# Last mixture of experts: rows sorted by expert through DRAM, one expert per tile of 128 rows

**Profiler page.** How to read it: one execution, slowest core, us unless ns; L and a number is a source line. 1 busy time by engine, 2 the same in 40 slices (tenths; PEclk the granted TensorE clock), 3 DMA queues, 4 the chain that set the end, 5 groups by cost and what they waited for, 6 DMA issues and landing times.

```text
span 932.7 us, 18754 instructions
## 1 busy us (share of the span) xinstructions
PE 783.2 (84%) x5994; PEld 502.8 (54%) x5994; DVE 738.6 (79%) x2255; ACT 474.9 (51%) x739; POOL 242.4 (26%) x262
## 2 busy tenths in 40 slices
PE   4387756576898888886998698899899999999997
PEld 3255522233554554553565154667576776776775
DVE  6988899999787979799777677587567777777666
ACT  1133312212355454644353145644788888887884
POOL 3799998920044444444000000000000000000000
PEclk9787768788599999999799577999899999999999
DMA  4322222200000000000000000000000000000000
GB/s 135 85 68 69 76 69 67 61 0 0 1 1 1 0 0 0 0 1 1 1 0 1 1 0 1 1 1 1 1 2 1 11 0 0 11 0 0 13 2 12
DMA packets 15544, 16.15 MB, mean 17 GB/s; under 512 B 3455, under 2 KB 14859, under 8 KB 15500
## 3 DMA queue, kind: packets, MB, share of 16 engines
q1 hardware_dynamic: 15500, 15.61, 5.8%
HBM read 14.56 MB, written 1.05 MB: 17 GB/s over the span
## 4 chain that ended last, share of the span: by engine, by line
PE 41%; issue 18%; DVE 16%; POOL 8%; POOLq 7%; ACT 7%; DVEq 1%; DMA 0%; SPq 0%; ACTq 0%
PE pb L601 8%; PE pb L603 8%; PE pb L602 8%; POOLq L310 7%; POOL WH L309 4%; DVE o L1302 3%; PE pb L991 3%; PE pb L671 3%; PE pb L690 2%; DVE big L1550 2%; POOL WL L311 2%; PE pb L1009 2%; PE pb L681 2%; ACT hh L508 1%; DVE xn L1108 1%
## 5 line engine op out<-in xcount | busy, mean ns | idle before, releaser
L601 PE MATMUL pb<-WH,hh 128*128 (+2 forms) x1120 | 212.1, 232 | 40.3 <-POOL hl L326 22.0
L602 PE MATMUL pb<-WH,hl 128*128 (+2 forms) x1120 | 211.3, 232 | 0.0
L603 PE MATMUL pb<-WL,hh 128*128 (+2 forms) x1120 | 210.9, 231 | 0.0
L1617 DVE TENSOR_TENSOR hl<-big,hh 128x1024 f16<-128x1024 f32 x96 | 117.2, 1224 | 70.8 <-ACT hh L508 69.0
L601 PEld LDWEIGHTS pb<-WH,hh 128*128 128x128 f16 x1120 | 110.7, 99 | 75.3 <-issue 24.4
L601 PE MATMUL pb<-xh,WH 128*128 (+1 forms) x344 | 133.7, 389 | 19.7 <-DVE xl L1277 17.1
L504 ACT ACTIVATE big<-pb,col 128x512 f32<-128x512 f32 x192 | 126.1, 687 | 38.8 <-PE pb L603 38.5
L602 PE MATMUL pb<-xh,WL 128*128 (+1 forms) x344 | 133.5, 388 | 0.0
L603 PE MATMUL pb<-xl,WH 128*128 (+1 forms) x344 | 133.2, 387 | 0.0
L326 POOL TENSOR_TENSOR hl<-big,hh 128x512 f16<-128x512 f32 x72 | 83.5, 1181 | 167.3 <-ACT hh L473 167.3
L602 PEld LDWEIGHTS pb<-WH,hl 128*128 128x128 f16 x1120 | 110.8, 99 | 14.1 <-issue 4.2
(11 more groups left out here) (203 smaller groups left out, 1369.3 us busy)
## 6 DMA issues: line engine op xcount, KB each, us to landing
raw<-moe_w SPq DMA_DIRECT2D x56, 192.0 KB, 2.4
out<-X SPq DMA_DIRECT2D x4, 256.0 KB, 2.3
X<-x SPq DMA_DIRECT2D x1, 768.0 KB, 9.6
aw<-attw SPq DMA_DIRECT2D x1, 704.0 KB, 8.1
mw<-mlp_w SPq DMA_DIRECT2D x1, 512.0 KB, 3.7
ctxT<-ctx SPq DMA_DIRECT2D x1, 256.0 KB, 2.7
aw<-attw SPq DMA_DIRECT2D x1, 256.0 KB, 2.9
X<-x SPq DMA_DIRECT2D x1, 256.0 KB, 3.8
```

The costliest lines, as they stand in the source:

```text
L601: mm(dst, sh, mh, start=start, stop=False)
L602: mm(dst, sl, mh, start=False, stop=False)
L603: return mm(dst, sh, ml, start=False, stop=stop)
L1617: ins = tt(hl[:, j, at, :], big[:, j, at, :], hh[:, j, at, :], ALU.subtract)
```

**Starting point.**

| what | value |
|---|---|
| time, median of 3 runs | 931.57 us (930.46 to 931.89) |
| span of the profiled execution | 932.7 us |
| mean granted TensorE clock | 0.899 of full speed |
| TensorE busy, share of the span | 84% |
| VectorE, ScalarE, GpSimd busy | 79%, 51%, 26% |
| 660 to 920 us: TensorE / VectorE / ScalarE / GpSimd busy | 256.5 / 188.2 / 217.1 / 0 us of 260 |
| 660 to 920 us: granted clock, DMA | 1.00, 4 GB/s |
| whole span: DMA | 16.15 MB, mean 17 GB/s |

**Computes.**

```python
def _L3_ffn_ref(x, Wg, Wup, bup, Wdown, bdown):
    E, K = 12, 3
    gate_logits = jnp.einsum('bsd,de->bse', x, Wg)
    topw, sel = jax.lax.top_k(gate_logits, K)
    topw = jax.nn.softmax(topw.astype(jnp.float32), axis=-1).astype(x.dtype)
    cw = jnp.einsum('bsk,bske->bse', topw, jax.nn.one_hot(sel, E, dtype=x.dtype))
    h = jax.nn.gelu(jnp.einsum('bsd,edh->ebsh', x, Wup) + bup[:, None, None, :], approximate=False)
    y = jnp.einsum('ebsh,ehd->ebsd', h, Wdown) + bdown[:, None, None, :]
    return jnp.einsum('bse,ebsd->bsd', cw, y)
...
    x = x + _L3_ffn_ref(_layernorm(x, axis=-1), L3_ffn_Wg, L3_ffn_Wup, L3_ffn_bup, L3_ffn_Wdown, L3_ffn_bdown)
    return x
```

**Patch.** The last mixture is rewritten. Each half of the tokens (two batches, 8 tiles of 128) is handled alone. VectorE finds the three experts of each token; matmuls with a triangular and a full matrix of ones count the tokens ahead of it with the same expert, and so give each of its three rows a place in a DRAM array, sorted by expert (1,024 places an expert). GpSimd writes the rows there (24 indirect DMAs a half, 128 rows of 512 bytes each). VectorE works out which expert and place each of 35 jobs has (24 full tiles and up to 11 more for the experts' remainders). Per job SyncE loads 128 rows, TensorE turns them, multiplies them with the weights of one expert, found through registers, and the result is stored to DRAM at the same place. GpSimd gathers three rows for each token (24 indirect DMAs a half), and VectorE adds them, weighted. Both biases become small matmuls. The DRAM arrays are filled with zeros ahead of it (four arrays of 7 MB, on SyncE's queue behind the weights). The loops over experts are gone; the jobs are unrolled. Routing and slots of all four batches stand on VectorE's queue ahead of the first job's split.

```diff
+TOP3 = 3
+HALF = 2
+HTILES = HALF * TILES
+SLOTS = HALF * SEQ
+EXTRA = E3 - 1
+JOBS = HTILES * TOP3 + EXTRA
+GROUP = 4
+ROWS3 = E3 * SLOTS + EXTRA * P
...
 # SyncE
+            for h in range(HALVES):
+                sp.dma_start(xs_d[h].rearrange("(p r) d -> p r d", p=P),
+                             bcast(zeros[:, :], 1, ROWS3 // P)).then_inc(ld["zero"], 16)
+                sp.dma_start(ys_d[h].rearrange("(p r) d -> p r d", p=P),
+                             bcast(zeros[:, :].bitcast(F32), 1, ROWS3 // P)).then_inc(ld["zero"], 16)
+            def load_rows(n):
+                h, g = divmod(n, GROUPS)
+                if g == 0:
+                    sp.wait_ge(sent[h], 16 * HTILES * TOP3)
+                    sp.wait_ge(s["map"], h + 1)
+                if n >= 4:
+                    sp.wait_ge(s["xs_mm"], n - 3)
+                for j in range(g * GROUP, min(JOBS, (g + 1) * GROUP)):
+                    at = sp.value_load(job_row[0:1, PLACES * h + j:PLACES * h + j + 1], min_val=0, max_val=ROWS3 - P)
+                    sp.dma_start(xsort[:, n % 4, j % GROUP, :], xs_d[h][bass.ds(at, P), :])\
+                        .then_inc(xs_ld[n % 4], 16)
...
+                    sp.wait_ge(s["y"], i + 1)
+                    sp.dma_start(ys_d[h][bass.ds(at, P), :], y_out[:, i % 4, :]).then_inc(ys_st[i % 4], 16)
...
 # GpSimd
+            pool.wait_ge(ld["zero"], 32 * HALVES)
+            for b in range(BATCHES):
+                h = b // HALF
+                pool.wait_ge(s["xh"], b + 1)
+                pool.wait_ge(s["xl"], b + 1)
+                pool.wait_ge(s["slot"], b + 1)
+                for t in range(TILES):
+                    for k in range(TOP3):
+                        at = bass.IndirectOffsetOnAxis(ap=slot3[:, TILES * b + t, k:k + 1], axis=0)
+                        pool.indirect_dma_start(xs_d[h], at, rows16[h][:, TILES * (b % HALF) + t, :], None)\
+                            .then_inc(sent[h], 16)
+            for h in range(HALVES):
+                for i in range(4):
+                    pool.wait_ge(ys_st[i], 16 * len(range(i, JOBS * (h + 1), 4)))
+                if h:
+                    pool.wait_ge(s["x"], HALF)
+                for t in range(HTILES):
+                    for k in range(TOP3):
+                        at = bass.IndirectOffsetOnAxis(ap=slot3[:, HTILES * h + t, k:k + 1], axis=0)
+                        pool.indirect_dma_start(fetched[TOP3 * t + k], None, ys_d[h], at).then_inc(got[t // TILES], 16)
...
 # ScalarE
+                def hidden(i):
+                    act.wait_ge(s["up"], i + 1)
+                    if i >= 2:
+                        act.wait_ge(s["split"], i - 1)
+                    A_(h_full[i % 2], pb[i % 2][:, :], ACT.Gelu, scale=1.0 / WSCALE).then_inc(s["act"], 1)
+                    if i % 2 == 0:
+                        act.wait_ge(s["act"], i + 1)
+                        if i >= 2:
+                            act.wait_ge(s["down"], i - 1)
+                        A_(h_hi[i % 2], h_full[i % 2], ACT.Copy).then_inc(s["hh"], 1)
...
 # TensorE
+                def up(i, n, at):
+                    if i >= 2:
+                        pe.wait_ge(s["act"], i - 1)
+                    bank = pb[i % 2]
+                    x0 = 2 * P * (i % JOBS % GROUP)
+                    mm(bank[:, :], bup16[:, :], bcast(pickup[:, bass.ds(at // P, 4)], 2, P), start=True, stop=False)
                     for c in range(4):
-                        if guard:
-                            pe.wait_ge(s["act"], 4 * g - 3 + c)
-                        pairs(pb[c][:, :], wpair(W_UP + e * 512 + c * P),
-                              (xh[:, b, :], xl[:, b, :]), True, True).then_inc(s["up"], 1)
+                        ins = pairs(bank[:, c * P:(c + 1) * P], wpair(W_UP + at + c * P),
+                                    (xsT[n % 2][:, x0:x0 + P], xsT[n % 2][:, x0 + P:x0 + 2 * P]), False, c == 3)
+                    ins.then_inc(s["up"], 1)
+                def down(i, at):
+                    pe.wait_ge(s["split"], i + 1)
+                    if i >= 2:
+                        pe.wait_ge(s["y"], i - 1)
+                    dst = pb[2 + i % 2][:, 0:P]
+                    flat = pickdn[:, :, :].rearrange("p e c -> p (e c)")
+                    mm(dst, flat[:, bass.ds(at // P, 1)].to_broadcast([LO_DOWN + E3, P]), bd16[:, :],
+                       start=True, stop=False)
+                    for c in range(4):
+                        tok = slice(c * P, (c + 1) * P)
+                        ins = pairs(dst, (h_hi[i % 2][:, tok], h_lo[i % 2][:, tok]),
+                                    wpair(W_DOWN3 + at + c * P), False, c == 3)
                     ins.then_inc(s["down"], 1)
...
+                for b in range(1, BATCHES):
+                    turn_normal("f3", b)
+                    first_product("f3", b)
+                    count(b)
+                for h in range(HALVES):
+                    pe.wait_ge(s["map"], h + 1)
+                    for g in range(GROUPS):
+                        n = GROUPS * h + g
+                        pe.wait_ge(s["xsT"], n + 1)
+                        _, ats = nc.values_load_multi_w_load_instructions(
+                            job_w[0:1, PLACES * h + GROUP * g:PLACES * h + GROUP * (g + 1)],
+                            engines=(mybir.EngineType.PE,), min_val=0, max_val=(E3 - 1) * 512)
+                        for j in range(GROUP * g, min(JOBS, GROUP * (g + 1))):
+                            i, at = JOBS * h + j, ats[j % GROUP]
+                            up(i, n, at)
+                            if j % GROUP == 1 and n + 1 < HALVES * GROUPS:
+                                turn(n + 1)
+                            late.append((i, at))
+                            if len(late) > 2:
+                                down(*late.pop(0))
...
 # VectorE
+                weigh3(0)
+                slots3(0)
+                for b in range(1, BATCHES):
+                    prep("f3", b, *range(15))
+                    norm_free("f3", b - 1)
+                    prep("f3", b, 15, 16)
+                    low_rows(b)
+                    route3(b)
+                    weigh3(b)
+                    slots3(b)
+                    if b % HALF == HALF - 1:
+                        map3(b // HALF)
+                    if b == HALF - 1:
+                        biases3()
+                dve.wait_ge(s["gate"], BATCHES)
+                for i in range(HALVES * JOBS):
+                    split(i)
+                    if i >= 2:
+                        result(i - 2)
+                    at = i - JOBS - 22
+                    if 0 <= at < 2 * TOP3 * HALF and at % 2 == 0:
+                        combine(at // 2 // TOP3, at // 2 % TOP3)
+                result(HALVES * JOBS - 2)
+                result(HALVES * JOBS - 1)
+                for b in range(HALF, BATCHES):
+                    for k in range(TOP3):
+                        combine(b, k)
...
```

More of the change, by code:

```diff
@@ L78 @@
 LN_COUNT = 16
+TOP3 = 3
+HALF = 2
+HTILES = HALF * TILES
+SLOTS = HALF * SEQ
+HALVES = BATCHES // HALF
+EXTRA = E3 - 1
+JOBS = HTILES * TOP3 + EXTRA
+GROUP = 4
+GROUPS = -(-JOBS // GROUP)
+PLACES = GROUP * GROUPS
+ROWS3 = E3 * SLOTS + EXTRA * P
+LO_UP, LO_DOWN = 64, 32
 class Chain:
@@ L125, in build @@
         wr = sb("wr", [P, E0 + E1 + E3])
-        raw = [sb(f"raw{i}", [P, PIECE]) for i in range(2)]
-        scaled = [sb(f"scaled{i}", [P, PIECE]) for i in range(2)]
+        raws = sb("raws", [P, 2, PIECE])
+        raw = [raws[:, i, :] for i in range(2)]
+        scaleds = sb("scaleds", [P, 2, PIECE])
+        scaled = [scaleds[:, i, :] for i in range(2)]
         scale64 = sb("scale64", [P, 1])
@@ L190, in build @@
         qsum = sb("qsum", [P, 2])
+        zeros = sb("zeros", [P, 2 * P], F16)
+        ident16 = sb("ident16", [P, P], F16)
+        bup16 = sb("bup16", [LO_UP + 4 * E3, P], F16)
+        pickup = sb("pickup", [LO_UP + 4 * E3, 4 * E3], F16)
+        bd16 = sb("bd16", [LO_DOWN + E3, P], F16)
+        pickdn = sb("pickdn", [LO_DOWN + E3, E3, 4], F16)
+        mask3 = sb("mask3", [P, HTILES, E3], F16)
+        gate3 = sb("gate3", [P, NTILES, TOP3])
+        slot3 = sb("slot3", [P, NTILES, TOP3], U32)
@@ new lines, in build @@
+        work = scaleds[:, :, :].rearrange("p a b -> p (a b)")
+        chosen = work[:, 0:144].rearrange("p (t k e) -> p t k e", k=TOP3, e=E3)
+        placed = work[:, 144:288].rearrange("p (t k e) -> p t k e", k=TOP3, e=E3)
+        place3 = work[:, 288:336].rearrange("p (t e) -> p t e", e=E3)
+        slotf = work[:, 336:348].rearrange("p (t k) -> p t k", k=TOP3)
+        exp3 = work[:, 348:360].rearrange("p (t k) -> p t k", k=TOP3)
+        base3 = work[:, 360:372]
+        steps8 = work[0:1, 372:380]
@@ new lines, in build @@
+        upto = work[0:1, 380:524].rearrange("p (e f) -> p e f", f=E3)
+        jobs = work[0:1, 524:524 + PLACES]
+        tilesof = work[0:1, 560:572]
+        cumul = work[0:1, 572:584]
+        job_e = work[0:1, 584:584 + PLACES]
```

(213 more changed lines are left out.)

182 lines of the change are left out of this document (84 added, 98 removed).

**After the run.** The edit cost 1.9% of the run time.

The changed kernel takes 949.0 us (median of 4 runs, 947.67 to 950.13) against 931.06 us before: the ratio is 1.0189, with a 95% interval from 1.0174 to 1.0204. It is slower by about 18 us. The profiled execution took 947.67 us, and its span is 945.4 us.

The account below looks back on a forecast made before the run. TensorE was taken to bound the last mixture before the change. After it: first tile at about 719 us, 70 tiles at 2.1 us (147 us) to 866, then a 42 us tail: 908 us, between 868 and 960.

Parts of the forecast that it names:

- TensorE bounded the last mixture before: Last mixture, from 656.8 us: TensorE is the bound, working 256.5 of 260 us on all 12 experts for every token.
- The work of a job on TensorE: Work per tile of 128 rows: TensorE 1.7 us in all, beside 1.2 us on ScalarE and 1 us on VectorE.
- 2.1 us a job: Tiles of the last mixture: chain and register loads not entirely hidden, 2.1 us each, 147 us for 70.
- The allowance of 0.4 us: Per tile: time above TensorE's 1.7 us, giving 2.1, for the up-to-down chain and register loads not entirely hidden.
- The head: Ahead of the tiles, from 656.8 us: VectorE finishes routing all four batches, first tile at about 719 us.
- the 17 us: Ahead of the first tile: time for tables, maps and biases, 17 us on top of the three batches.
- One routing was read as 5.7 us: Routing ahead of the tiles: one routing took about 5.7 us in the profile before the change.
- the 15 us: Ahead of the first tile: routing with normalization, transposes and slots, estimated at 15 us for each of three batches.
- GpSimd's scatters fit into the head: GpSimd's queue: its scatters should fit into the time ahead of the first tile; no size given.
- The tail: Behind the tiles: the second half's 24 gathers at 1.3 us each, with store, combination and output, 42 us.
- The strongest way to the other side: Gather or scatter 2.5 us, tail 70; TensorE short of ready tiles, 2.6 us each; about 971 us; slower overall: 0.25.

**Why the prediction was wrong.**

The prediction was 908 us, faster, with a range from 868 to 960; the kernel takes 949.0 us, inside that range, but slower than the 931.06 us before.

**Main cause.** The expert is chosen while the kernel runs, so TensorE's own queue has to load registers (18 times) and compute 18 weight addresses for each job of 28 short products. With the experts made constants alone, the kernel took 901.0 us: 48 us are this. Of them 24 us come with the address computations (924.9 us with them and only two loads), and 24 us more when the 18 loads are added, though the loads without the computations cost 3.6 us (904.6 us), hardly more than the runs' spread. Taken against the kernel before, which was timed anew beside each run, the two parts are 22 and 26 us. The part of the computations is counted from a kernel that the stores of the results already hold up: where it is undisturbed, constant addresses make a job in 1.92 us, and computed ones take 2.44. A load with its eight register instructions takes about 1 us of the queue. As long as the queue runs ahead of the multiplications, that is hidden; the address computations keep it from running ahead, and each load then stops TensorE for about 1.5 us (28.6 us in 18 stops; with two loads 3.1 us, with the loads but constant addresses 6.4 us). The kernel before had 532 register instructions on its three product lines from 660 to 920 us, beside 2,852 products; now there are 18 a job, 1,260, beside 1,939 products in 197 us. The Trainium skill, in "Perfetto Trace Analysis", section "Sequencer Loop", says that a sequencer pushes an engine's instructions into a queue and works off control instructions itself. The trace agrees: register instructions of 0.03 to 0.15 us stand on TensorE's sequencer between the products.

Point by point:

- *TensorE bounded the last mixture before, all experts for every token, and this work would shrink.* Right. It took 276 us; the 70 jobs take 198.7 us. It is still TensorE that sets the pace, though now by its queue and not by its multiplications.
- *The work of a job on TensorE, 1.7 us, on ScalarE 1.2 us, on VectorE 1 us.* The partners were sized well: ScalarE has 0.60 + 0.63 / 2 + 1.01 / 4 = 1.17 us, VectorE, 0.2 above the forecast, 0.69 + 0.43 / 2 + 0.28 = 1.19 us a job. For TensorE only the multiplications were counted, and 0.2 us too few: undisturbed, with constant addresses, they take 1.92 us.
- *2.1 us a job with the chain of gelu, copy and subtraction and the register loads, 147 us in all.* This is the step that failed: the jobs took 2.84 us each, 198.7 us, 52 us more than forecast. The allowance of 0.4 us had been put on waits for partners and on loads without a row for either, and the address computations, 0.74 us of queue time a job, were not in the sum. TensorE waited for its partners 0.5 us in all. That the kernel with constant experts makes a job in 2.15 us is chance and does not save the figure: there the stores of earlier results hold up the jobs, a wait that the prediction did not have.
- *The head: three batches of 15 us and 17 us for tables, maps and biases, first job at 719 us.* It started at 705.4. The order of the head was right (the routing of four batches on one chain with TensorE and ScalarE), but both terms were too large. A batch takes less than 15 us: the normalized tokens of the third and fourth batch follow each other at 679.3 and 693.1 us, 13.8 us apart. In place of the 17 us, 7.0 go to tables, map and biases (668.4 to 675.4 us) and 4.4 to the turn, the copy and the register load behind the last routing (701.0 to 705.4). One routing was read as 5.7 us; the rows that the prediction names for it put 6.7 us between their two starts, but the 15 us were an estimate and not added up from it. The same estimate says that GpSimd's scatters fit into the head: the first half's did (issued by 686 us), the second half's ran on to 720 us beside the jobs. The loads of the first half's sorted rows began at 688.5 us, each landing about 1.8 us later, yet TensorE turned the first rows at 701.3 us only: in its queue the turn stands behind the products of the second half's routing. What an earlier start gives was not tried.
- *The tail: 24 gathers at about 1.3 us, 42 us with store, combination and output.* Right in what it is made of, and in size by luck, since the 1.3 us had no row behind them: 0.95 us and 0.30 us between, 41.3 us in all. With the second half's gathers left out the kernel took 920.3 us, 28.7 less.
- *The strongest way to the other side, 2.6 us a tile for want of ready tiles and 2.5 us a gather, 971 us.* Jobs that slow came true (2.84 us), but not for want of tiles: TensorE's stops are its own queue's. The slow gathers did not (1.25 us).

In sum: 908 - 14 (head) + 52 (jobs) - 1 (tail) is 945, the span of the profiled execution. Against the kernel before, the jobs save 77 us of the 276, and head and tail, which were hidden or short there, cost 90; the difference, 13, is that of the two spans. The medians differ by 18 because the profiled executions lie on opposite sides of them: the one after took 947.67 us, 1.3 under its median, and the one before, estimated from its span (later runs of that kernel take 1.8 to 1.9 us more than theirs), about 934.6, some 3.5 over. Either cost would have decided the outcome: with constant experts the kernel is 3.3% faster than before, without the last gathers 1.2%. What the head costs was read from the trace and not tried by a run.

**What to carry to other kernels.**

When the instructions of an engine take their addresses from registers, count its register work per unit of multiplication: the kernel before spread its computed addresses over products of 512 columns or over four tiles of tokens, and here the same addresses serve one tile. Here the loads of registers cost 0.2 us each (3.6 us in 18) while the queue was ahead of the engine, and more than their own 1 us when it wasn't (stops of 1.5 us), so measure the pair, not the parts. And when a stage that was interleaved with another is made to sort, multiply and gather in order, add up its head and tail first: here 90 us had to be earned back before the sparser work could pay.

**What the runs showed that was not expected.**

Two costs were not additive: the loads took 3.6 us by themselves, hardly clear of the spread, and 24 us beside the address computations, with 18 loads of the same length in both cases.

An indirect DMA of 128 rows had the same pace whether it wrote rows of 512 bytes or fetched them: a median of 0.97 us for a scatter and 0.95 us for a gather, 48 of each, and 0.30 us between two.

Filling the four DRAM arrays, four times 6,848 KB, cost nothing that can be seen: 127 to 290 GB/s ran for some 120 us early in the kernel, the last attention stage's final reciprocal starts at 646.6 us after and at 649.6 before, and the part from 0 to 640 us has TensorE busy for 506.0 us after against 503.8 before (293.08 + 210.70).
